# Ten weighted rows summed on VectorE to one tile per part, and one PE mix through the identity per part in place of five

### What does this kernel compute?

```python
seq_hidden = take_along_axis(g[items], alias_inputs[:, :, None], axis=1)   # 1024 x 50 x 128
sess = seq_hidden.sum(axis=1)
q = sess @ Wq.T + bq;  k = seq_hidden @ Wk.T + bk;  v = seq_hidden @ Wv.T + bv
w = softmax(einsum('bd,bld->bl', q, k) / sqrt(128))
sess_emb = einsum('bl,bld->bd', w, v)
scores = (12 * normalize(sess_emb)) @ normalize(g).T                      # 1024 x 37501, float32
```

### What was edited?

DVE goes on after its addition of halves: it adds rows 2 and 3 to rows 0 and 1, then row 4 to row 1, then row 1 to row 0, each step waiting for the one before. PE multiplies only row 0 of each part with the identity.

```diff
@@ mix
                     pe.wait_ge(seq_weighted, g * PARTS + x + 1)
-                    for l in range(PART // 2):
-                        last = pe.matmul(mix_ps, seq_part(parity, WEIGHT_ORDER[x])[:, l, :], ident[:, :],
-                                         start=(x == 0 and l == 0), stop=(x == PARTS - 1 and l == PART // 2 - 1))
-                    last.then_inc(seq_mixed, 1)
+                    pe.matmul(mix_ps, seq_part(parity, WEIGHT_ORDER[x])[:, 0, :], ident[:, :],
+                              start=(x == 0), stop=(x == PARTS - 1)).then_inc(seq_mixed, 1)
...
-            ATT_STEPS = PARTS + 2 * (PARTS - 1) + 7
+            ATT_STEPS = 4 * PARTS + 2 * (PARTS - 1) + 7
...
                     half = rows_of[:, 0:PART // 2, :]
-                    dve.tensor_tensor(half, half, rows_of[:, PART // 2:PART, :], ALU.add).then_inc(seq_weighted, 1)
+                    step(dve.tensor_tensor(half, half, rows_of[:, PART // 2:PART, :], ALU.add))
+                    step(dve.tensor_tensor(rows_of[:, 0:2, :], rows_of[:, 0:2, :], rows_of[:, 2:4, :], ALU.add))
+                    step(dve.tensor_tensor(rows_of[:, 1, :], rows_of[:, 1, :], rows_of[:, 4, :], ALU.add))
+                    dve.tensor_tensor(rows_of[:, 0, :], rows_of[:, 0, :], rows_of[:, 1, :], ALU.add).then_inc(seq_weighted, 1)
```

### What did one profiled run look like?

How to read it: one execution, slowest core, us unless ns; L and a number is a source line. 1 busy time by engine, 2 the same in 40 slices (tenths; PEclk the granted TensorE clock), 3 DMA queues, 4 the chain that set the end, 5 groups by cost and what they waited for, 6 DMA issues and landing times.

```text
span 11469.0 us, 128374 instructions
## 1 busy us (share of the span) xinstructions
PE 6399.0 (56%) x33706; PEld 5647.2 (49%) x33706; DVE 7816.1 (68%) x18755; ACT 1291.8 (11%) x1188; POOL 7678.2 (67%) x8024
## 2 busy tenths in 40 slices
PE   3011555656565555555555555555555555555499
PEld 3011555555555555555555555555555555555344
DVE  9999999899998555555555555555555555555654
ACT  2433222222220000000000000000000000000344
POOL 0001777777777777777777777777777777777664
PEclk9855777777777778777777777777777777777799
DMA  0000222222222222222222222222222222322287
GB/s 20 0 0 19 54 55 54 53 54 53 54 54 63 62 61 62 61 62 62 62 61 58 59 58 58 58 58 58 58 59 58 58 58 58 97 62 62 62 299 296
DMA packets 801884, 763.28 MB, mean 67 GB/s; under 512 B 520979, under 2 KB 634260, under 8 KB 801430
## 3 DMA queue, kind: packets, MB, share of 16 engines
q0 software_dynamic: 256512, 525.85, 17.6%
q1 hardware_dynamic: 468050, 190.76, 5.9%
q10 hardware_dynamic: 77124, 44.34, 1.3%
HBM read 562.34 MB, written 198.00 MB: 66 GB/s over the span
## 4 chain that ended last, share of the span: by engine, by line
POOL 41%; issue 21%; PE 16%; DMA 11%; DVE 10%; ACT 1%; POOLq 0%; DVEq 0%; SPq 0%; ACTq 0%
POOL room L565 41%; PE banks L667 12%; DMA room<-in_emb,edges 5%; DMA room<-h_table,edges 5%; PE banks L746 2%; DVE table L1179 2%; DVE table L1176 2%; DVE table L1210 1%; DVE table L1213 1%; DMA out_scores<-room 1%; DVE table L1198 1%; PE banks L609 0%; PE banks L630 0%; DVE room L1490 0%; DVE table L1322 0%
## 5 line engine op out<-in xcount | busy, mean ns | idle before, releaser
L667 PE MATMUL banks<-room 128*128 128x128 f32 x30464 | 5540.7, 357 | 4107.6 <-DMA room<-h_table,edges 2024.1
L667 PEld LDWEIGHTS banks<-room 128*128 128x128 f32 x30464 | 5108.7, 262 | 4538.8 <-DMA room<-in_emb,edges 1995.8
L1322 DVE TENSOR_TENSOR table<-table,banks 128x256 f32 x7616 | 3145.5, 413 | 3308.9 <-PE banks L667 3275.9
L565 POOL DMA_INDIRECT room<-in_emb,edges x3808 | 3654.8, 960 | 2264.1 <-DMA tile_place<-tile_places 1103.9
L565 POOL DMA_INDIRECT room<-h_table,edges x3808 | 3619.6, 951 | 1177.0 <-issue 1053.8
L1297 DVE TENSOR_SCALAR room<-row_f,edges 128x256 f32<-128x256 f32 x7616 | 3171.2, 417 | 13.1 <-DMA h_table<-table 9.9
L939 ACT ACTIVATE room<-table 128x896 f32 (+1 forms) x42 | 39.8, 949 | 4805.6 <-DVE table L1322 4797.1
L589 POOL DMA_INDIRECT room<-g_table,room x400 | 402.6, 1006 | 232.1 <-issue 119.5
L746 PE MATMUL banks<-table,room 128*128 (+1 forms) x1184 | 516.8, 592 | 9.6 <-ACT room L976 9.3
L630 PE MATMUL banks<-ident,table 128*128 128x128 f32 x208 | 48.0, 419 | 780.1 <-DVE table L1182 773.2
L630 PEld LDWEIGHTS banks<-ident,table 128*128 128x128 f32 x208 | 40.4, 221 | 786.2 <-issue 455.9
(11 more groups left out here) (190 smaller groups left out, 2651.1 us busy)
## 6 DMA issues: line engine op xcount, KB each, us to landing
out_scores<-room SPq DMA_DIRECT2D x288, 512.0 KB, 3.4
room<-in_emb,edges POOLq DMA_INDIRECT x3808
room<-h_table,edges POOLq DMA_INDIRECT x3808
room<-in_emb SPq DMA_DIRECT2D x98, 192.0 KB, 2.6
edges<-sorted_edges SPq DMA_DIRECT2D x952, 12.0 KB
tile_place<-tile_places SPq DMA_DIRECT2D x952, 0.0 KB
h_table<-table ACTq DMA_DIRECT2D x4, 2432.0 KB
g_table<-table ACTq DMA_DIRECT2D x4, 2432.0 KB, 11.5
```

The source lines that it names most:

```text
L565: pool.indirect_dma_start(rows[:, q % 4 * QUARTER + t, :], None, source, bass.IndirectOffsetOnAxis(edges[q // 2][:, at:at + 1], 0),).then_ ...
L667: last = pe.matmul(product_ps(q, t)[:, h * DIM:(h + 1) * DIM], places[:, (q % 2) * QUARTER + t, h * P:(h + 1) * P], rows[:, q % 4 * QUARTE ...
L1322: dve.tensor_tensor(into, into, product_ps(q, t), ALU.add).then_inc(folds[y] if t < QUARTER - 1 else folded[y][q % 4], 1)
```

### How fast was the old version?

| | before |
| --- | --- |
| time, median of 3 | 11484.71 us (11479.97 to 11488.85) |
| profiled execution's own time | 11470.84 us |
| its span | 11469.0 us |
| PE busy, share of span | 6399.0 us (56%) |
| DVE busy, share of span | 7816.1 us (68%) |
| last stretch with session groups, from about | 10831 us |

### What was predicted before the run?

PE was taken to bound the overlapped groups. Waiting of 27 us in seven groups and 4 us in the first made 31 us; 11 us of clock made 42 us, so 11527 us, range 11505 to 11548.

### What happened to the run time?

About level: a run takes 0.39% more time than it did.

| | before | after |
| --- | --- | --- |
| time, median of 7 | 11487.71 us (11479.97 to 11497.20) | 11530.89 us (11528.61 to 11536.52) |
| span of the profiled execution | 11469.0 us | 11533.3 us |
| PE records | 33,706 | 33,386 |
| DVE busy | 7816.1 us | 7847.1 us |

The ratio is 1.0039 with a 95% interval of 1.0028 to 1.0050: 43 us longer (32 to 57 us).

A forecast was written before the change was run, and what follows sets the result against it.

The forecast's parts named there:

- PE sets the pace of the overlapped groups: Seven overlapped groups: PE busy 71.61 us of a steady 74 us group, so its savings or waits reach the end.
- The strongest way to the other side: Overlapped groups: stores set the pace, late scores catch up, only 4 us remain, 11489 us; chance of within 0.2%: 0.12.
- a part would take about 3.37 us on DVE: Weighting on DVE: three dependent additions, estimated at 0.43 us each, lengthen a part from 2.3 us.
- a group pays 3.9 us net for the wait: Mix of each overlapped group: fifth part ready 4.8 us later, mixing about 1 us shorter; 27 us for seven.
- the first group, which runs alone, pays 4 us: First group's mix: five times 1.07 us for additions, 1 us back from the saved products.
- the clock would fall and cost 11 us: Scores after the mix: waits of about 3 us may drop PE's clock; 1.6 us a group counted, at most 3.

### Why was the prediction right?

The prediction was 11527 us, 42 us more than before; measured were 11530.89 us, 43 us more. The main cause is the one it named: DVE's three further additions lengthen each part from 2.27 to 3.38 us, and PE, which takes score slots (1,024 columns of scores) and mixes in a fixed order, can't finish a mix before the last part is there. With the additions alone, PE still multiplying five tiles, the kernel took 44 us more than before (ratio 1.0038, interval 1.0023 to 1.0052); with the single product alone it took 5 us less (0.9995, interval 0.9985 to 1.0004).

- That PE sets the pace of the overlapped groups, so that its waits reach the end: right. Behind the mixes nothing was caught up; the stretch from a norm to the next session sum did not shrink but grew by 3.0 us over seven groups, and the stretch from the last norm to the end took 70.5 us, as it did before. The strongest way to the other side, stores that pace the groups and absorb the delay, did not show: the rate of the DMA engines fell, from 296 to 274 GB/s.
- That a part would take about 3.37 us on DVE: 3.38 us. The addition of 256 elements, estimated at 0.43 us between two sizes in the rows, took 0.426 us (mean of 40). The Trainium skill's page "VectorE: DVE Perf Modes" gives, in its section on the TRN2 errata, (N + 151) / 0.96 ns for a float32 addition of two tensors and vouches for it at 512 and 2,048 elements. An estimate by that formula for 256 is 424 ns, and the trace agrees with its 426 ns.
- That a group pays 3.9 us net for the wait: 4.1 us. It was measured by filling PE's waits with products of the identity, so that the clock stayed at 1.00 throughout the mix: the stretch from weighting to norm was then 22.8 us in each of the seven groups, against 18.7 us before, and the whole kernel still took 36 us more than before. Seven groups pay 28.6 us, 27 were forecast.
- That the first group, which runs alone, pays 4 us: 5.6 us. The term was too small because the single product did not give back the 1 us that was counted. The additions cost 5 x 1.11 us. PE's granted clock was 0.50 through this mix, the 1.2 GHz level, where before it had come to 1.00 by 10866 us, after the first two parts. The single product's two records took 0.79 us at that clock, so that DVE's wait from the last addition to the scaling of the mix shrank only from 1.48 to 0.89 us; and the products with `Wv` and its bias behind it took 0.80 and 0.79 us in place of 0.49 and 0.48, which cost those 0.6 us again. With the single product alone, too, this group took 16.8 us, as before.
- That the clock would fall and cost 11 us: it fell, and cost about 15 us in the profiled execution, in two places of which only one was foreseen; the 1.6 us a group behind the 11 us were picked, not worked out. Within the seven mixes it was 6.0 us, the difference to the kernel with filled waits. The other 9.4 us lie between the transpose of the next session sum and the next weighting, which the change does not touch: there the granted clock fell in five of seven groups (0.64 over 3 us in one), and the four records of a score slot took up to 3.62 us instead of 1.88 us. Before, the granted clock was 1.00 there in every group, and none lost more than 0.5 us.
- Together the terms of the traces are 28.6 us of waiting in seven groups and 5.6 us in the first (31 forecast), 6.0 + 9.4 us of clock (11 forecast) and 3.0 us between a norm and the next session sum (none forecast), 52.6 us. What made the 3.0 us is not shown: PE's waits for the session sum, at the end of that stretch, grew from 7.4 to 10.5 us, but not in the groups whose stretch grew, and with only the first of the three additions this stretch summed to 262.0 us, less than the 264.8 us before. So every term came out above its forecast in this pair of traces, and that the forecast of 42 us lies 1 us from the difference of the medians is in part luck.
- Windows of 3 us inside the mix have the granted clock at 0.50 or at 1.00, and values between only where the level changes. The Trainium skill's page "TensorE: Matmul & The Clock Gate" names in Part 1 two states of the activity-driven gate, half rate and full, and none between; the trace agrees.

What stays open is why the clock fell at the session sum. PE waited 1.78 us for the sum in a group where it fell and 1.76 us in a group of the kernel before where it did not, so the length of that wait does not decide it. These are PE's transpose of the sum and the slot behind it, in the kernel before and in the kernel after:

```profile
11214.94 0.33 PE L712 MATMUL banks<-ident,room 128*128 128x128 f32 x1 [1.76 <-DVE room L1467]
11215.98 1.88 PE L746 MATMUL banks<-table,room 128*128 128x512 f32 x4
...
11339.59 0.33 PE L712 MATMUL banks<-ident,room 128*128 128x128 f32 x1 [1.78 <-DVE room L1465]
11340.63 2.99 PE L744 MATMUL banks<-table,room 128*128 128x512 f32 x4
```

With the additions alone the clock stayed at 1.00 behind waits of 2.40 us in two groups. Filling the mixes alone reduced this loss from 9.4 to 2.8 us, and adding without saving products reduced it to 0.9 us. No run filled the wait for the session sum as well.

The profiled pair differs by 52.7 us in the session part and the medians by 43 us, with an interval of 32 to 57 us. Single executions of one kernel differ by 8 us and more, so the runs do not tell these two figures apart.

### What carries over to other kernels?

When work is moved off a busy engine, look at what that engine waits for next in its program order: here TensorE gave up 4.5 us of products a group, and even with no addition on VectorE that shortened a mix by only 1 us, since VectorE's parts, 2.27 us apart, were already nearly what paced it. With the parts 1.1 us further apart a mix took 4.1 us longer at full clock. Compare the two engines' arrival times at each handover, part by part, before adding to the one that arrives last; a busy share of 56% against 68% over the whole span says nothing of it. And count the clock with the waits: here waits of 2.88 and 2.58 us in one mix went with the half clock, at which the two slots of scores in that mix took 1.0 and 1.7 us longer.

### What did the runs show of the hardware that was not expected?

The granted clock fell to 0.50 while PE was far from idle: in the mix of the changed kernel it worked 1.78 and 1.33 us of two successive windows of 3 us (11199 to 11205), and was then at 0.50 for some ten microseconds. Products of the identity with itself, written to unused columns, kept it at 1.00 in the seven overlapped mixes, though PE then had 34 more products in each of them to do. In the traces the session part took 648.2 us with them and 662.2 us without; that the kernel as a whole is faster for it is not shown, since the ratios to the kernel before, 1.0029 (1.0019 to 1.0040) and 1.0039 (1.0028 to 1.0050), overlap.
